# Two-layer network on one core: products with v placed in front of score bursts, more buffers for transposed probabilities, filler products, one rope addition instead of two

## The edit

- "weigh" of the two-tile groups' first pairs and of the one-tile groups gets a lag of 4.97 or 4.98, so that two of three such steps stand directly before a score burst (bursts are at even units plus 0.01). The third kind keeps 3.44. Transposed probabilities get six buffers instead of four.
- The second layer's k is no longer copied to SBUF by ScalarE: VectorE reads it in its PSUM bank.
- The rope addition on GpSimd is one instruction of 128x512 instead of two of 128x256; VectorE writes the crossed half in reverse order for it.
- Filler products ("warm"), 128x128 with the identity, whose result is never read, are put in the head and the tail.
- The weights of the start are loaded and cut in the order wk, wq, wv, wfc.
- All places are new; among them, VectorE's first maxima (top0, top1, at -0.22) now stand before the first layernorm statistics of sequence 1 (ln, at -0.15); before they were at 0.01 and 0.02, and the statistics at -0.42. The "last" iteration can take steps from the tail table.

```diff
-S_BUFS, T_BUFS, W_BUFS, P_BUFS, PT_BUFS = 2, 2, 3, 4, 4
+S_BUFS, T_BUFS, W_BUFS, P_BUFS, PT_BUFS = 2, 2, 3, 4, 6
...
-    PE: {"weigh": (-3.08, 3.8, -1.62, 3.47), "score": (0.01, 0.01, 0.01, 0.01), "turn": (3.15, 2.16, 2.77, 2.7)},
-    ACTS: {"exps": (-0.11, -0.8, 0.12, -0.77), "copy": (2.26, 1.96, 2.45, 2.41), "leave": (4.31, 4.42, 0.53, 3.26)},
-    DVE: {"top": (0.01, -0.98, 0.52, -0.26), "rden": (1.13, 1.33, 1.62, 1)},
-    POOL: {"norm": (0.87, 1.07, 1.88, 1.14)},
+    PE: {"weigh": (-3.05, 4.97, 4.98, 3.44), "score": (0.01, 0.01, 0.01, 0.01), "turn": (3.02, 2.25, 3.22, 2.9)},
+    ACTS: {"exps": (-0.19, -0.94, 0, -0.95), "copy": (2.22, 1.93, 2.42, 2.41), "leave": (8.61, 4.9, 3.38, 3.39)},
+    DVE: {"top": (-0.22, -1.22, 0.45, -0.34), "rden": (1.61, 1.44, 1.68, 0.69)},
+    POOL: {"norm": (0.55, 0.74, 1.66, 1.03)},
...
-    DVE: {"ln": -0.42, "xnT": 2.39, "rope0": 4.07, "rope1": 4.42, "rope2": 6.43, "rope3": 6.87, "rope4": 8.5},
+    DVE: {"ln": -0.15, "xnT": 2.15, "rope0": 4.08, "rope1": 4.44, "rope2": 5.89, "rope3": 6.7, "rope4": 8.73},
...
+WARM = {"warm0": 1, "warm1": 2, "warm2": 24, "warm3": 4, "warm4": 13, "warm5": 2, "warm6": 13, "warm7": 14}
...
-            yield f"{kind}{u}", u + lags[2 * UNITS[u][1] + u % 2]
+            opening = kind == "weigh" and UNITS[u][1] and UNITS[u - 1][6]
+            yield f"{kind}{u}", u + lags[2 if opening else 2 * UNITS[u][1] + u % 2]
...
-CUT = ["wv", "wk", "wq", "wfc"]
+CUT = ["wk", "wq", "wv", "wfc"]
...
+            def keep_warm(it, chunk, n):
+
+                wait(pe, exp_done, it.count(chunk, NU, NU if it.kind == "tail" else 0))
+                for _ in range(n):
+                    mm(s_bank[0][:, 0:P], W["ident"][:], W["ident"][:], start=True, stop=True)
...
-                    elif name == "k":
-                        w = full(it, chunk, step)
-                        reuse(act, gap_done, it, chunk, 2, span)
-                        act_fn(k_sb[:, cols], w[:, cols], ACT.Copy).then_inc(k_ready, 1)
...
-                        tt(crossed[i % 2][:], w, W["rot"][:, 1:3, :], ALU.mult).then_inc(rope_prod, 1)
+                        tt(crossed[i % 2][:, ::-1, :], w, W["rot"][:, 1:3, :], ALU.mult).then_inc(rope_prod, 1)
...
-                        dve.wait_ge(k_ready, it.count(chunk, 1, 1))
+                        w = full(it, chunk, step.replace("wkv0", "k"))
...
-                        for odd in range(2):
-                            tt(direct[i % NR][:, odd, :], direct[i % NR][:, odd, :], crossed[i % 2][:, 1 - odd, :], ALU.add).then_inc(rope_done, 1)
+                        tt(direct[i % NR][:], direct[i % NR][:], crossed[i % 2][:], ALU.add).then_inc(rope_done, 2)
```

More of the change, by code:

```diff
@@ L76 @@
 EACH_SEQUENCE = {
-    PE: {"xnT": 2.04, "rope0": 2.78, "rope1": 3.15, "rope2": 5.23, "V": 5.29, "rope3": 6.4, "fc0": 7.69,
-          "rope4": 7.92, "fc1": 9.54, "y": 10.62},
-    ACTS: {"lna": 0.81, "xnT": 1.75, "V": 4.56, "fc0": 6.51, "fc1": 9.26, "y": 11.65},
-    DVE: {"ln": -0.42, "xnT": 2.39, "rope0": 4.07, "rope1": 4.42, "rope2": 6.43, "rope3": 6.87, "rope4": 8.5},
-    POOL: {"ln": 0.42, "rope0": 4.28, "rope1": 4.93, "rope2": 7.02, "rope3": 7.04, "fc0": 7.21, "rope4": 8.17,
-          "fc1": 9.92},
@@ L83 @@
-    SP: {"ln": 0.41, "rope0": 4.14, "rope1": 4.52, "rope2": 5.52, "rope3": 7.37, "rope4": 7.98},
+    PE: {"xnT": 2.25, "rope0": 2.72, "rope1": 3.13, "rope2": 4.45, "V": 5.57, "rope3": 6.22, "fc0": 7.72,
+          "rope4": 8.76, "fc1": 8.94, "y": 10.63},
+    ACTS: {"lna": 0.42, "xnT": 1.49, "V": 5.16, "fc0": 7.06, "fc1": 8.74, "y": 10.37},
+    DVE: {"ln": -0.15, "xnT": 2.15, "rope0": 4.08, "rope1": 4.44, "rope2": 5.89, "rope3": 6.7, "rope4": 8.73},
+    POOL: {"ln": 0.06, "rope0": 4.24, "rope1": 4.77, "rope2": 6.9, "rope3": 6.99, "fc0": 8.11, "rope4": 8.33,
+          "fc1": 9.43},
@@ L84 @@
+    SP: {"ln": 0.46, "rope0": 4.3, "rope1": 4.52, "rope2": 5.55, "rope3": 7.68, "rope4": 7.98},
 }
 EACH_CHUNK = {
[L86 to L97, removed]
+    PE: {"att0/0": 24.36, "att1/0": 25.4, "att0/1": 29.8, "att1/1": 31.47, "x1t": 32.26, "zhT": 37.34, "zT": 40.15,
+          "k": 42.88, "v": 45.25, "my": 46.12, "r": 48.18, "x2": 51.7, "x2t": 52.18, "gT": 57.6, "kk0": 59.27,
+          "kk1": 60, "kk2": 60.86, "gr": 60.95, "kk3": 63.86, "kv0": 64.64, "kv1": 65.49},
@@ new lines @@
+    ACTS: {"x1t": 31.94, "x1n": 35.69, "zhT": 37.31, "zT": 39.13, "v": 45.4, "wkv2": 45.76, "r": 48.76,
+          "x2": 51.02, "x2t": 51.32, "x2n": 53.06, "gT": 57.73, "kk0": 58.44, "kk1": 59.95, "kk2": 60.98,
+          "gr": 61.75, "kk3": 62.88},
+    DVE: {"lif0": 13.07, "lif1": 17.2, "xadd": 20.75, "x1/0": 24.81, "x1/1": 30.98, "x1s": 33.68, "mix": 38.69,
+          "wkv0": 43.71, "wkv1": 45.32, "my": 47.18, "wkv3": 47.59, "wkv4": 48.34, "wkv6": 49.68, "wkv5": 50.57,
+          "wkv7": 50.58, "x2s": 52.7, "gmix": 58.97, "kv1": 64.98, "fin": 69.45},
@@ L98 @@
+    POOL: {"x1s": 34.96, "diff": 37.33, "wkv2": 46.56, "wkv4": 49.26, "x2s": 53.24, "fx": 54.98, "gT": 57.72,
+          "kk0": 59.36, "kk1": 60.73, "kk2": 60.81, "kk3": 63.56},
+    SP: {"cm": 0, "fin": 71.3},
 }
 HEAD = {
[L100 to L107, removed]
+    PE: {"xnT/0": -11.42, "rope0/0": -7.83, "rope1/0": -7.52, "rope2/0": -6.79, "warm6": -6.52, "rope3/0": -5.84,
+          "V/0": -5.11, "rope4/0": -4.16, "warm7": -0.73, "fc0/0": -0.22, "fc1/0": 2.23, "y/0": 3.97,
+          "dft0": 11.46, "dft1": 12.3, "dft2": 14.18},
@@ new lines @@
+    ACTS: {"lna/0": -9.68, "xnT/0": -8.94, "V/0": -4.36, "fc0/0": -2.27, "fc1/0": 1.2, "y/0": 5.44, "dft0": 10.33,
+          "dft1": 12.02, "dft2": 13.22},
+    DVE: {"ln/0": -12.52, "cut0": -9.9, "xnT/0": -9.82, "cut1": -8.46, "rope0/0": -8.42, "rope1/0": -6.84,
+          "rope2/0": -6.03, "rope3/0": -4.92, "rope4/0": -3.83, "cut2": -2.42},
+    POOL: {"ln/0": -10.71, "rope0/0": -9.3, "rope1/0": -6.26, "rope2/0": -5.52, "rope3/0": -3.06, "rope4/0": -2.96,
+          "fc0/0": -2.62, "fc1/0": 2.16},
@@ L110 @@
 TAIL = {
-    PE: {"x2": 2.66, "x1t@0": 3.89, "x2t": 4.88, "x1t@1": 8.9, "gT": 10.27, "zT@0": 12.73, "zhT@0": 14.03,
[6 rows of a table removed]
-    ACTS: {"x2": 3.34, "x1t@0": 3.41, "x2t": 4.95, "x2n": 5.49, "x1n@0": 6.5, "x1t@1": 7.66, "gT": 9.34,
[6 rows of a table removed]
-    DVE: {"wkv5": 0.08, "wkv6": 0.4, "wkv7": 5.25, "x2s": 5.92, "x1s@0": 7.85, "x1s@1": 10.46, "gmix": 11.95,
[5 rows of a table removed]
-    POOL: {"fx": 4.55, "x2s": 6.07, "x1s@0": 7.58, "gT": 9.34, "x1s@1": 10.46, "diff@0": 11.8, "kk0": 14.56,
[4 rows of a table removed]
-    SP: {"fin": 19.19, "fin@0": 44.88, "fin@1": 50.5},
+    PE: {"x1t@0": 3.03, "x2": 3.09, "x2t": 5.23, "x1t@1": 8.59, "warm0": 9.64, "gT": 11.34, "zhT@0": 12.18,
[7 rows of a table added]
+    ACTS: {"x2": 3.61, "x1t@0": 4.77, "x2t": 5.3, "x2n": 5.72, "x1n@0": 5.9, "x1t@1": 7.07, "gT": 10.3,
[6 rows of a table added]
+    DVE: {"wkv6": 0.45, "wkv5": 1.39, "wkv7": 4.96, "x2s": 5.23, "x1s@0": 6.45, "x1s@1": 10.1, "gmix": 11.07,
[5 rows of a table added]
+    POOL: {"fx": 5.6, "x2s": 5.81, "x1s@0": 6.75, "gT": 10.37, "x1s@1": 10.74, "kk0": 12.2, "diff@0": 12.22,
[4 rows of a table added]
+    SP: {"fin": 18.16, "fin@0": 47.52, "fin@1": 51.45},
 }
+WARM = {"warm0": 1, "warm1": 2, "warm2": 24, "warm3": 4, "warm4": 13, "warm5": 2, "warm6": 13, "warm7": 14}
 def spikes_of(y):
@@ L186, in steps_of @@
     found, head, tail = [], HEAD[engine], TAIL[engine]
-    for name, place in places(engine):
-        turn = int(place // NU)
-        if kind != "tail":
+    if kind not in ("last", "tail"):
+        for name, place in places(engine):
+            turn = int(place // NU)
             if 0 <= c - turn < NC and not (c == turn and name in head):
                 found.append((place - turn * NU, -turn, name))
[L192 to L197, removed]
     if kind in ("start", "first"):
         found += [(place % NU, -int(place // NU), name) for name, place in head.items() if place // NU == c]
+    if kind in ("last", "tail"):
+        of = []
+        for name, place in places(engine):
+            halves = name + "@0" in tail
+            of += [(place - 3 * NU, NC - 3, name), (tail[name] if halves and name in tail else place - 2 * NU, NC - 2, name)]
+            if halves:
+                of += [(tail[name + "@0"], NC - 1, name + "@0"), (tail[name + "@1"], NC, name + "@1")]
+            else:
+                of.append((tail.get(name, place - NU), NC - 1, name))
+        of += [(place, NC - 1, name) for name, place in tail.items() if name.startswith("warm")]
+        first = (c - NC) * NU
+        found = [(place, chunk - c, name) for place, chunk, name in of
+                 if first <= place and (kind == "tail" or place < 0)]
     return [(chunk, name) for place, chunk, name in sorted(found, key=lambda x: x[0])]
@@ L315 @@
 DEN_OPS = 5
-CUT = ["wv", "wk", "wq", "wfc"]
-EARLY = [("ident", [P, P]), ("wv", [P, HKV * D]), ("wk", [P, 1, 2, P]), ("rot", [P, 3, S]), ("wq", [P, PAIRS // 2, 2, P]),
+CUT = ["wk", "wq", "wv", "wfc"]
```

(21 more changed lines are left out.)

## What the kernel has to compute

```python
xn = layernorm(x)
# layer 0, attention: 16 heads, 4 heads of k and v, head size 64
q, k, v = rope(xn @ Wq), rope(xn @ Wk), xn @ Wv
scores = where(causal, q k^T / 8, -1e30);  out = softmax(scores) @ v @ Wo
# layer 0, feed forward: y = relu(xn @ W_fc.T)**2 @ W_proj.T, then spikes of 5 integrate-and-fire steps
x = x + out + spikes(y) / 5
xn = layernorm(x)
# layer 1: h = layernorm(xn), mixes of h with h shifted by one token
k, v, r = xk @ Wk.T, xv @ Wv.T, sigmoid(xr @ Wr.T)
x2 = xn @ short.T + (r * wkv(decay, first, k, v)) @ Wo.T   # wkv: running maximum and two running sums over time
x2 = x2 + sigmoid(gr @ Wr2.T) * (relu(gk @ Wk2.T)**2 @ Wv2.T)   # on layernorm(x2)
x = x + x2 + real(ifft(fft(xn) @ w)) + bias
```

## The kernel as it stood

| | |
|---|---|
| median of 3 runs | 747.38 us (747.22 to 750.28) |
| the profiled execution's own time | 748.66 us |
| its span | 746.9 us |
| TensorE matmul busy | 667.2 us (89%) |
| VectorE, ScalarE, GpSimd busy | 535.8, 507.8, 518.1 us (72%, 68%, 69%) |
| granted TensorE clock, mean | 0.968 of full speed |

### Profiler output for the unedited kernel

How to read it: one execution, slowest core, us unless ns; L and a number is a source line. 1 busy time by engine, 2 the same in 40 slices (tenths; PEclk the granted TensorE clock), 3 DMA queues, 4 the chain that set the end, 5 groups by cost and what they waited for, 6 DMA issues and landing times. The chain is left out here.

```text
span 746.9 us, 14936 instructions
## 1 busy us (share of the span) xinstructions
PE 667.2 (89%) x4250; PEld 452.0 (61%) x4250; DVE 535.8 (72%) x1211; ACT 507.8 (68%) x1628; POOL 518.1 (69%) x556
## 2 busy tenths in 40 slices
PE   4399999889999999899999999899999999897736
PEld 3376677567655667566665667566665667454324
DVE  6255746698768897598768897598767897476581
ACT  1277776868697677867687677867687677874522
POOL 4175957677777788687777778686778778645443
PEclk9599999999999999999999999999999999999877
DMA  7211212021201202021111202021111202000000
GB/s 232 67 46 34 66 29 75 5 63 31 54 26 35 71 18 60 0 60 46 49 28 32 74 14 63 0 56 49 46 32 28 77 13 60 3 14 1 0 14 15
DMA packets 35463, 31.50 MB, mean 42 GB/s; under 512 B 6112, under 2 KB 32480, under 8 KB 35424
## 3 DMA queue, kind: packets, MB, share of 16 engines
q1 hardware_dynamic: 35424, 31.03, 15.4%
HBM read 7.94 MB, written 2.10 MB: 13 GB/s over the span
## 5 line engine op out<-in xcount | busy, mean ns | idle before, releaser
L769 ACT ACTIVATE probs<-s_bank,negmax 128x256 f32<-128x256 f32 (+1 forms) x512 | 208.1, 433 | 94.4 <-DVE negmax L933 94.4
L1150 POOL TENSOR_TENSOR probs<-probs,rden 128x512 f32<-128x512 f32 x192 | 210.8, 1107 | 81.0 <-DVE rden L989 80.9
L933 DVE TENSOR_REDUCE negmax<-s_bank 128x2 f32<-128x512 f32 (+1 forms) x192 | 122.8, 680 | 39.4 <-PE s_bank L595 39.1
L1158 POOL TENSOR_TENSOR direct<-direct,crossed 128x256 f32<-128x256 f32 x160 | 125.2, 807 | 34.4 <-DVE crossed L1007 34.3
L590 PE MATMUL s_bank<-k_rot,q_rot 64*128 64x256 f32 (+1 forms) x1024 | 111.8, 348 | 33.6 <-ACT probs L769 27.2
L785 ACT ACTIVATE probsT<-t_bank 128x512 f32<-128x512 f32 x192 | 118.6, 621 | 20.1 <-PE t_bank L607 19.7
L590 PEld LDWEIGHTS s_bank<-k_rot,q_rot 64*128 64x128 f32 x1024 | 77.4, 191 | 63.2 <-issue 39.2
L607 PE MATMUL t_bank<-ident,probs 128*128 128x128 f32 x768 | 112.5, 276 | 1.5 <-POOL probs L1150 1.5
L769 ACT ACTIVATION_READ_ACCUMULATOR probs<-s_bank,negmax 128x1 f32 x512 | 112.0, 219 | 0.0
L607 PEld LDWEIGHTS t_bank<-ident,probs 128*128 128x128 f32 x768 | 87.7, 140 | 36.4 <-issue 24.6
L625 PE MATMUL o_bank<-probsT,v_sb 128*64 128x256 f32 (+1 forms) x640 | 104.6, 439 | 2.0 <-ACT probsT L785 2.0
(11 more groups left out here) (156 smaller groups left out, 1277.3 us busy)
## 6 DMA issues: line engine op xcount, KB each, us to landing
q_rot<-direct SPq DMA_DIRECT2D x256, 64.0 KB, 2.0
k_rot<-direct SPq DMA_DIRECT2D x64, 64.0 KB, 2.0
x_tok<-in_x_rows SPq DMA_DIRECT2D x16, 128.0 KB, 2.4
x_cm<-in_x_cols SPq DMA_DIRECT2D x8, 256.0 KB, 3.1
out_cols<-fin SPq DMA_DIRECT2D x7, 256.0 KB, 2.1
o_T<-in_wq SPq DMA_DIRECT2D x1, 512.0 KB, 5.2
wo<-in_wo SPq DMA_DIRECT2D x1, 512.0 KB, 6.0
rot<-in_rot SPq DMA_DIRECT2D x1, 384.0 KB, 4.3
```

The costliest lines, as they stand in the source:

```text
L769: ins = act_fn(p[:, i, :], s[:, i, :], ACT.Exp, bias=negmax[:, u % S_BUFS, i:i + 1], accum_out=den[:, u % P_BUFS, i:i + 1])
L933: nc.vector.tensor_reduce(negmax[:, u % S_BUFS, 0:n], heads(s_bank[u % S_BUFS], n), AX_X, ALU.max, negate=True).then_inc(negmax_done, 1)
L1150: tt(p, p, rden[:, u % P_BUFS, 0:n].unsqueeze(2).broadcast_to([P, n, 512 // n]), ALU.mult).then_inc(normed_p, 1)
L1158: tt(direct[i % NR][:, odd, :], direct[i % NR][:, odd, :], crossed[i % 2][:, 1 - odd, :], ALU.add).then_inc(rope_done, 1)
```

## Forecast, written ahead of the run

The prediction took TensorE to bound the kernel and subtracted 3 us (waiting), 6 (stream), 5 (head) and 2 (tail) from 747.4 us, giving 731.4 us, range 721 to 743.

## Measured

New time over old: 0.9828, so faster.

| | before | after |
|---|---|---|
| median | 748.68 us (747.22 to 750.28) | 735.64 us (734.83 to 736.92) |
| span of the profiled execution | 746.9 us | 734.0 us |
| its granted clock, mean | 0.968 | 0.981 |
| TensorE, VectorE, ScalarE, GpSimd busy | 667.2, 535.8, 507.8, 518.1 us | 672.4, 520.9, 506.1, 478.9 us |

The ratio is 0.9828 (95% interval 0.9807 to 0.9849): the change makes the kernel about 13 us faster. The medians before are those of the same chip and session as the kernel compared.

A forecast was written before the change was run, and what follows sets the result against it.

The forecast's parts named there:

- Its reading of the bound: Between 160 and 650 us TensorE is busy 467.58 of 490 us at clock 1.00, leaving at most 22.4 us of waiting.
- Its four terms: Savings of 3 us in waiting, 6 us in TensorE's stream, 5 us in the head and 2 us at the end.
- 5 us, all on the path: Head: placing the first maxima ahead of sequence 1's statistics on VectorE saves about 5 us, all on the path.
- TensorE has nothing else to do there: Head: TensorE has no other work while the first maximum is delayed, so the about 5 us count in full.
- 0.12 us for leaving the partial form: TensorE's stream: the first full product behind a product with v occupies 0.23 us against 0.11, so leaving costs about 0.12 us.
- the 6 us that were counted: Loop: eight of twelve weigh steps a chunk run into scores, saving 7.7 us over 8 chunks, counted as 6.
- its way to the other side: Later products with v and new order make in-order engines wait; the 22.4 us double, giving 757 us; slower had chance 0.05.
- The 3 us for less waiting: 160 to 650 us: k copy and rope additions leaving ScalarE and GpSimd buy about 3 of 22.4 us of waiting.
- The 2 us for the tail: Last 47 us, clock 0.78, TensorE busy 29.09 us: fillers and new places may give 2 us back.

## Review

### Why the prediction was right on the sum and wrong in most of its terms

The prediction was 731.4 us, range 721 to 743, and faster; 735.64 us was measured. Its reading of the bound holds: TensorE is busy for about 96% of the loop before and after, at full clock. Its four terms fare unequally, and it had no term for chunk 1, which got 4.6 us shorter, or for the last chunk, which got 3.0 us longer. That the sum is only 4 us off is in part luck, as errors of both signs offset each other.

**The main causes of the measured 13 us**, by the stretches of the traces, are the first maxima placed ahead of the layernorm statistics (about 4.8 us) and the new order of TensorE's products around the score bursts in the loop (5.7 us) and in chunk 1 (4.6 us); the last chunk took 3.0 us back.

1. *The first maxima ahead of the layernorm statistics on VectorE.* Before, VectorE stood for 9 us on token rows that landed at 29.4 us, while scores ready at 25.3 us waited behind it. With the old order put back into the changed kernel alone, it took 741.27 us instead of 735.64, and the head with chunk 0 took 97.9 us instead of 93.2, so this order is worth 4.7 of the 5.6 us by which that stretch got shorter. The prediction counted 5 us, all on the path. The size is right and that step of the reasoning is not: the first maximum came 5.7 us sooner; with that order alone in the old kernel it came 6.0 us sooner, but 2.5 us of it were given back before chunk 1, and the gain was 2.9 us by the spans. "TensorE has nothing else to do there" was too strong: the second burst of scores waits for the exponentials of the first in either order. Why the changed kernel keeps more of it is not shown. The transfer of the rows was itself issued only at 26.50 us, so issuing it sooner may be another cure, which was not tried.

2. *The joined partial products in the loop, together with the new places.* A join is a product with v (on 128x64 of the array) that stands directly before scores (on 64x128). The prediction took 0.12 us for leaving the partial form, from the first fp32r product behind a product with v (0.23 us against 0.11). That step misread the row. The same first product takes 0.21 us behind plain transposes, in the trace before:

```profile
311.01 0.60 PE L607 MATMUL t_bank<-ident,probs 128*128 128x128 f32 x4
311.36 0.37 PE L550 MATMUL w_bank<-xnT,wq_upper 128*128 128x256 f32 x1
311.57 0.28 PE L551 MATMUL w_bank<-xnT,wq_rest 128*128 128x256 f32 x1
```

   So nearly all of the difference belongs to fp32r products behind products of another type. What a join saves is the entry: 0.53 us for four transposes ahead of a partial product, 0.44 us ahead of a full one. The old kernel with the new lags of the products with v alone had 0.66 us less stream in each chunk, 0.08 us a join. Over eight chunks that is 5.3 us, near the 6 us that were counted, but by another mechanism, which is luck. The Trainium skill (TensorEngine Tiling (Array Packing), Tiling Modes, Key Properties) says that changing the tiling mode drains TensorE; by that rule the change from column to row tiling inside a join should cost too. The trace shows a product with v to take 1.01 us to scores and 1.02 us to a full product, so going to scores costs no more than going to a full product, and one entry is saved.

   The prediction also added this gain as free, with the waits only as its way to the other side. It isn't free: the new lags alone made the old kernel 0.8% slower (755.76 us), since TensorE's idle time in five chunks rose from 18.5 to 28.3 us. In the changed kernel it is 17.5 us; the other new places are what differs, and none of them was tried by itself. Together they give 5.7 us over five chunks. With the eight products moved one step, directly behind the scores, the changed kernel took 747.92 us, more than the joins' entries are worth (seven a chunk, an estimated 5 us in all). In the trace of one of its longer executions the granted clock fell to half (1.2 GHz) in four of five chunks behind the wait of 1.8 us that both orders have, 1.65 us each time. In chunks 0 and 1 the waits for exponentials were 1 us longer, and half clock followed them. So a product with v in front of scores that have to wait also fills their wait. The prediction had no such term.

3. *Chunk 1, 4.6 us less,* which the prediction did not have. Before, TensorE waited there 3.11 us for exponentials, and then ran at half clock until about 144 us:

```profile
139.71 1.39 PE L590 MATMUL s_bank<-k_rot,q_rot 64*128 64x128 f32 x16 [3.11 <-ACT probs L769]
141.04 1.04 PE L595 MATMUL s_bank<-maskb,identb 128*128 128x512 bf16 x2
141.87 0.63 PE L541 MATMUL w_bank<-ident,x_tok 128*128 128x128 f32 x2
142.43 1.79 PE L625 MATMUL o_bank<-probsT,v_sb 128*64 128x256 f32 x8
```

   After, the wait in that place is 2.44 us and the next scores take 1.09 us to the next start, the full-clock value. Idle time of TensorE in the chunk fell from 6.0 to 4.7 us, and its busy time from 71.79 to 68.52 us. Of these 3.3 us about 1.6 us are the half clock, estimated from the four rows above against the same rows at full clock, 0.7 us are eight joins at the price above, and 0.3 us are work put off, as the second layer's product for r now stands across the cut; the rest is not traced. The gain does not come from the head or from the fillers: the chunk keeps its 73.2 us with the statistics first again and without any fillers. With the new lags of the products with v alone in the old kernel the wait was 2.44 us too and the clock stayed at 1.00, but other waits left the chunk at 77.5 us; with the products behind the scores in the changed kernel the wait was 3.45 us, the clock fell, and it took 76.8 us.

**The terms that missed.** The 3 us for less waiting were 1.0 us over the five chunks, and the rope addition has no part in it: with two additions back the kernel took 735.87 us. The 2 us for the tail were none. The last chunk got 3.0 us longer, with a wait of 1.9 us for a rectified copy on ScalarE and about 1.7 us lost to half clock behind it (in the run with two additions the last chunk kept full clock and took 71.1 us, against 72.7 us in the changed kernel and 69.7 us before), and the tail stayed at 78.5 us. The fillers raised the tail's clock from 0.85 to 0.91 and gave nothing back: without any of them the kernel took 734.44 us. A mean clock is no loss in itself where the engine mostly waits for others; the prediction had priced it as one. The Trainium skill (TensorE: Matmul & The Clock Gate, Part 1) describes the gate as throttled by default and released by activity; the fillers do so here, but in this tail the products that ran faster waited longer for others.

What stays open: how the 5.7 us of the loop divide between joins and single new places beyond the 3.3 us of stream that the joins gave alone, the k read in its bank by itself, the order of the weights, and 1.4 us of the last chunk's 3.0. None of these was tried by itself.

### What to carry to other kernels

Read the head for an engine that runs its steps in order and stands on a late DMA in front of work whose inputs are ready: moving the first maxima past the statistics of one sequence was the cheapest third of this change. When a step is moved to shorten the stream of the bounding engine, count the waits that its delay makes downstream as well; here the saving was 0.66 us a chunk, the new waits 2 us, and only together with a new order of everything else was it a gain. Look also at what stands directly before a wait and what directly behind it: work that is ready shortens the wait when it is put in front. Price fillers by the chain behind them and not by the clock that they raise.

### What the runs showed of the hardware

- A product on part of the array (128x64 or 64x128) directly behind a full one costs 0.09 us of stream (four transposes take 0.53 us to it and 0.44 us to a full product); a 64x128 one directly behind a 128x64 one costs no more than a full one there (1.01 and 1.02 us for the product with v). An fp32r product of 256 columns directly behind fp32 ones takes 0.21 us to the next start, 0.11 us behind another fp32r one.
- The granted clock can depend on the order of neighbours: with the same wait of 1.8 us ahead of it, the stretch ran at full clock in all five loop chunks where the product with v came before the scores, and at half clock in four of five where it came behind them, with another 0.3 us of wait. The changed kernel itself fell there once, in its last chunk, and so did the one with two rope additions put back, in chunk 5. In chunk 1 half clock followed the waits of 3.11 us (before) and 3.45 us (products with v behind the scores), and full clock went on behind one of 2.44 us (changed kernel); in chunk 0 a wait of 2.44 us was followed by half clock. What tips it is not settled.
- One GpSimd addition of 128x512 took 1310 ns in the changed kernel. Two of 128x256 took 2 x 807 ns in the kernel before and 2 x 763 ns put back into the changed one (all means), so the relief per addition was 0.22 us there, where the rows before suggested 0.30 us. By the medians (1277 ns against 2 x 732 ns in both kernels) it was 0.19 us.
